# Trailing steps of a graph attention kernel with resident operands, its forward scan in pieces, and its softmax copies on one engine

**Profile.** The page is one execution under the profiler, slowest core; times in us unless marked ns, Lnnn a source line. Parts: engine busy times, 40 slices in busy tenths (PEclk is TensorE's granted clock), DMA queues, the critical chain, the costliest instruction groups (busy, mean ns, idle before and its releaser), DMA issues.

```text
span 2723.6 us, 74380 instructions
## 1 busy us (share of the span) xinstructions
PE 2178.1 (80%) x15819; PEld 1744.0 (64%) x15819; DVE 2003.2 (74%) x5711; ACT 1341.6 (49%) x2995; POOL 1447.7 (53%) x1458
## 2 busy tenths in 40 slices
PE   3268888888888888888888888865288887989895
PEld 2167777777777777777777777764277775444443
DVE  4769999999999999999998777755866667020204
ACT  1057777777787877777877666630100002010101
POOL 4357667666676766676766777720088882000000
PEclk8579999999999989999989999975599998999997
DMA  3454445444444544555544444434177773424241
GB/s 68 56 109 125 122 122 124 123 125 121 124 127 119 126 119 120 126 124 121 124 121 122 119 118 118 116 95 82 30 217 215 213 215 130 189 107 189 112 185 37
DMA packets 395384, 344.08 MB, mean 126 GB/s; under 512 B 284796, under 2 KB 325184, under 8 KB 392639
## 3 DMA queue, kind: packets, MB, share of 16 engines
q1 hardware_dynamic: 252175, 233.47, 31.2%
q0 software_dynamic: 69056, 54.09, 8.9%
q10 hardware_dynamic: 74096, 55.77, 7.3%
HBM read 236.91 MB, written 105.21 MB: 126 GB/s over the span
## 4 chain that ended last, share of the span: by engine, by line
PE 34%; DVE 31%; issue 17%; DVEq 12%; DMA 2%; POOL 2%; ACT 1%; SPq 0%; ACTq 0%; POOLq 0%
PE bank L1071 12%; DVE bufR L1339 7%; PE bank L954 6%; PE bank L942 4%; DVE bufR L1351 4%; DVEq L1508 4%; DVE bufR L1338 3%; PE bank L944 3%; DVE qk L1316 2%; DVE bufR L1346 2%; PE bank L943 2%; DVEq L1339 2%; DVE bufP L1505 1%; DVE bufA L1296 1%; POOL bufA L559 1%
## 5 line engine op out<-in xcount | busy, mean ns | idle before, releaser
L567 POOL DMA_INDIRECT xg<-in_x_dram,idx_slot x800 | 976.7, 1221 | 508.1 <-ACT idx_slot L638 334.9
L942 PE MATMUL bank<-W2c,bufA 128*125 128x192 f32 x1600 | 439.1, 359 | 25.1 <-DVE bufP L1301 23.6
L1339 DVE TENSOR_SCALAR bufR<-iota_pair,mark_mem 125x250 bf16<-125x250 f16 x1424 | 444.7, 376 | 0.0
L954 PE MATMUL bank<-bufR 125*125 125x250 bf16 x1424 | 235.9, 289 | 189.7 <-DVE bufR L1339 112.9
L944 PE MATMUL bank<-Wlv,bufA 128*125 128x128 f32 x1600 | 374.5, 318 | 0.0
L608 POOL TENSOR_TENSOR bufA<-bufR,alpha_em 125x544 f32<-125x544 f32 x224 | 248.7, 1111 | 224.2 <-issue 184.5
L942 PEld LDWEIGHTS bank<-W2c,bufA 128*125 128x125 f32 x1600 | 282.5, 211 | 77.8 <-issue 56.1
L943 PEld LDWEIGHTS bank<-Wlk,bufA 128*125 128x125 f32 x1600 | 314.3, 208 | 0.0
L954 PEld LDWEIGHTS bank<-bufR 125*125 125x125 bf16 x1424 | 153.2, 140 | 237.8 <-issue 142.0
L1037 PE MATMUL bank<-bufA 125*125 125x136 f32 x1792 | 260.3, 289 | 36.5 <-DVE bufP L1505 24.4
L943 PE MATMUL bank<-Wlk,bufA 128*125 128x64 f32 x1600 | 282.9, 261 | 0.0
(11 more groups left out here) (232 smaller groups left out, 3977.6 us busy)
## 6 DMA issues: line engine op xcount, KB each, us to landing
v_table<-bufP SPq DMA_DIRECT2D x200, 272.0 KB
bufR<-v_table SPq DMA_DIRECT2D x112, 272.0 KB, 3.0
bufR<-v_table ACTq DMA_DIRECT2D x112, 272.0 KB, 3.0
alpha_em<-adj SPq DMA_DIRECT2D x9, 3125.0 KB, 11.0
bufA<-adj SPq DMA_DIRECT2D x9, 3125.0 KB, 9.8
bufR<-local_dst SPq DMA_DIRECT2D x224, 125.0 KB, 3.3
adj<-bufR SPq DMA_DIRECT2D x358, 62.5 KB
adj<-bufR ACTq DMA_DIRECT2D x356, 62.5 KB
```

Of the source, the lines that this page charges most:

```text
L567: pool.indirect_dma_start(xg[:, q * G + j, :], None, x, bass.IndirectOffsetOnAxis(ap=idx_slot[:, q, j:j + 1], axis=0)).then_inc(s_x_rows[q ...
L942: pe.matmul(pair_bank(j // 2)[:, j % 2, 0:DK + D], lhsT=hidT[:, q, e], rhs=W2c[:, :], start=True, stop=True)
L954: mm = pe.matmul(bank[4][0:P, t * PW:(t + 1) * PW], lhsT=ohl[:, k, t, j, :], rhs=ohp[:, k, t, j, :], start=(j == 0), stop=(j == JA - 1))
L1339: oh_pair = dve.tensor_scalar(ohp[:, k, t, j, :], iota_pair[0:P, :], pairA[:, bass.ds(2 * m + t, 1), j], None, ALU.is_equal)
```

**Timings so far.**

| what | value |
|---|---|
| time, median of 3 runs | 2722.23 us (2715.65 to 2729.54) |
| the profiled execution | 2725.38 us |
| span of its profile | 2723.6 us |
| VectorE busy | 2003.2 us (74%) |
| TensorE busy | 2178.1 us (80%) |
| trailing steps, first one-hot to first relayout copy | 1817.62 to 1888.68 us |
| relayout, transposes, copies | 1888.68 to 1905.8 us |
| forward scan, backward scan | 1905.93 and 1919.66 us, 13.70 us each |
| first subtraction, last subtraction's end | 1938.87 and 1964.2 us |
| first product of the weighted sum on GpSimd | 1976.70 us |

**Task.**

```python
q = (node_attr @ Wq).reshape(n, H, DQ // H)
...
alpha = jnp.einsum('ehq,qk,ehk->eh', q[dst], Wdot, k)
amax = jax.ops.segment_max(alpha, dst, num_segments=n)
ealpha = jnp.exp(alpha - amax[dst])
denom = jax.ops.segment_sum(ealpha, dst, num_segments=n)
attn = ealpha / denom[dst]
out = jax.ops.segment_sum(attn[..., None] * v, dst, num_segments=n)
return out.reshape(n, DV) @ Wout
```

**Modification.**

- Trailing steps: 23 query blocks are loaded into a place of their own, six (the last time five) after each half of the last two turns of the main loop; the destination rows of 20 steps come in three transfers after the last chunk's edge products, those of the last two steps into the old double buffer. SyncE's loop over the trailing steps is gone. On TensorE and VectorE the steps are unrolled, and VectorE loads the chunk numbers four at a time.
- Forward scan: ScalarE makes all 13 copies from four banks, and the scan runs in five pieces, each behind the copies that it needs.
- Softmax: six pieces instead of four, all copies back on ScalarE from three banks, the clearing of the accumulator on GpSimd, and the first eight value loads on SyncE alone.
- Not shown below: semaphores, and a helper tile of the count that moves to a place of its own.

```diff
@@ -39,7 +39,9 @@
     BUF = 10000
-    PIECES = [(0, 4), (4, 7), (7, 10), (10, 13)]
+    RELAID = [(0, 4), (4, 7), (7, 10), (10, 13)]
+    SCANNED = [(0, 4), (4, 7), (7, 10), (10, 12), (12, 13)]
+    PIECES = [(0, 1), (1, 4), (4, 7), (7, 10), (10, 12), (12, 13)]
     NC = E // GE
@@ -170,7 +172,11 @@
         keep_row, junk_row, late_row = (bufP[0:1, 4900 + 2 * SA * n:4900 + 2 * SA * (n + 1)].bitcast(F32) for n in range(3))
-        away = bufP[0:P, 4900:5400].rearrange("p (t j c) -> p t j c", t=2, j=JA)
+        away = sb("away", [P, 2, JA, P], BF16)
+        q_tail = bufP[:, 9600 - (SB - NC - 1) * QP * DK:9600].rearrange("p (s c) -> p s c", c=QP * DK)
+        dl_tail = [bufA[:, 0:3000].bitcast(BF16).rearrange("p (s e) -> p s e", e=GE),
+                   bufR[:, 4500:6500].bitcast(BF16).rearrange("p (s e) -> p s e", e=GE)]
+        DL_TAIL = [(NC + 2, 4, 0, 0), (NC + 6, 8, 0, 4), (NC + 14, 8, 1, 0)]
         q_now = bufP[:, 9600:9600 + 2 * QP * DK].rearrange("p (k c) -> p k c", k=2)
@@ -472,10 +481,25 @@
                 slot(i, 1, one_pair(i, 0))
+            def tail_blocks(some):
+                for s in some:
+                    b = sp.value_load(walkB[0:1, 1, s:s + 1], min_val=0, max_val=NB - 1)
+                    sp.dma_start(q_tail[:, s - NC - 1, :], q_table[bass.ds(b, 1)][0]).then_inc(s_q_tail, 16)
+
             for i in (IT - 2, IT - 1):
                 slot(i, 0, one_pair(i - 1, 1))
+                tail_blocks(range(NC + 1 + 12 * (i - IT + 2), NC + 7 + 12 * (i - IT + 2)))
                 slot(i, 1, one_pair(i, 0))
+                tail_blocks(range(NC + 7 + 12 * (i - IT + 2), min(SB, NC + 13 + 12 * (i - IT + 2))))
             store(IT - 1, 1)
+            sp.wait_ge(s_edges, done(NC - 1))
+            rows_in_line = local_dst.rearrange("s e -> (s e)")
+            for n, (s, m, home, at) in enumerate(DL_TAIL):
+                sp.dma_start(dl_tail[home][:, at:at + m, :].rearrange("p s e -> p (s e)"),
+                             rows_in_line[s * GE:(s + m) * GE].partition_broadcast(128)).then_inc(s_dl_tail[n], 16)
+            for q in range(2):
+                sp.wait_ge(s_ohT, done(NC + q))
+                load_dl(SB // 2 - 1, q)
             for k in range(2):
@@ -484,12 +508,6 @@
             sp.sem_inc(s_afree, 1)
-            with sp.Fori(IT, SB // 2 - 1) as i:
-                for q in range(2):
-                    next_block(q, 2 * i + q)
-                    next_row(i, q, 2 * i + q)
-            sp.wait_ge(s_q_edges, one_ago(SB - 2))
-            load_q(SB - 1, 1)
             sp.wait_ge(s_taken, NPAIR + 2)
@@ -505,7 +523,10 @@
             sp.wait_ge(s_sub, len(PIECES))
-            with sp.Fori(0, SB // NV) as i:
+            for u in range(NV):
+                c = sp.value_load(walkB[0:1, 0, u:u + 1], min_val=0, max_val=NC - 1)
+                sp.dma_start(v_ring[:, u, :], v_table[bass.ds(c, 1)][0]).then_inc(s_values_ld[u], 16)
+            with sp.Fori(1, SB // NV) as i:
                 for u in range(0, NV, 2):
@@ -597,8 +618,9 @@
             pool.sem_inc(s_weighted, NV)
-            pool.wait_ge(s_eTc, CG - CG // 2)
-            pool.wait_ge(s_eTa, CG // 2)
+            pool.wait_ge(s_sub, len(PIECES))
+            pool.memset(acc, 0.0).then_inc(s_acc0, 1)
+            pool.wait_ge(s_eTa, CG)
             with pool.Fori(0, SB // NV) as i:
@@ -772,19 +794,18 @@
             for r in range(CH):
-                act.wait_ge(s_alpha, NC + r + 1)
+                act.wait_ge(s_alpha, NC + 9 + r)
                 act.dma_start(not_last[r * H:(r + 1) * H, :], pens[2, r * CE:(r + 1) * CE].partition_broadcast(H)).then_inc(s_not_last, 16)
-            for k in range(1, CG, 2):
+            for k in range(CG):
                 act.wait_ge(s_alT, k + 1)
                 act.copy(al[:, k * GE:(k + 1) * GE].rearrange("c (p j) -> c j p", j=G),
-                         bank[1][:, 0:GE].rearrange("c (j p) -> c j p", j=G)).then_inc(s_ala, 1)
+                         bank[4 + k % 4][:, 0:GE].rearrange("c (j p) -> c j p", j=G)).then_inc(s_ala, 1)
...
                 for k in range(a, b):
-                    if k % 2 == 1:
-                        act.wait_ge(s_eT, k + 1)
-                        act.copy(by_row(alpha_em)[:, k], bank[5][0:P, :].rearrange("p (j r h) -> p j r h", j=G, r=CH)).then_inc(s_eTa, 1)
+                    act.wait_ge(s_eT, k + 1)
+                    act.copy(by_row(alpha_em)[:, k], bank[4 + k % 3][0:P, :].rearrange("p (j r h) -> p j r h", j=G, r=CH)).then_inc(s_eTa, 1)
@@ -792,7 +813,7 @@
             weights(*PIECES[-1])
-            with act.Fori(0, SB // NV) as i:
+            with act.Fori(1, SB // NV) as i:
                 for u in range(1, NV, 2):
@@ -955,14 +976,17 @@
-            def q_edges(i, k, s, o=bank[0]):
+            def q_products(k, s, block, o=bank[0]):
                 pe.wait_ge(s_ohT, done(s))
-                pe.wait_ge(s_q_now[k], 16 * i + 16)
                 for j in range(G):
...
                         mm = pe.matmul(o[0:P, j * DK:(j + 1) * DK], lhsT=ohT[:, k, j * P:(j + 1) * P],
-                                       rhs=q_now[0:P, k, t * DK:(t + 1) * DK], start=(t == 0), stop=(t == QP - 1))
+                                       rhs=block[:, t * DK:(t + 1) * DK], start=(t == 0), stop=(t == QP - 1))
                 mm.then_inc(s_q_edges, 1)
+
+            def q_edges(i, k, s, o=bank[0]):
+                pe.wait_ge(s_q_now[k], 16 * i + 16)
+                q_products(k, s, q_now[0:P, k, :], o)
@@ -996,17 +1020,19 @@
             pe.wait_ge(s_hidc, done(NC - 1))
-            with pe.Fori(IT, SB // 2) as i:
-                for q in range(2):
-                    pe.wait_ge(s_qk, 2 * i + q - 1)
-                    q_edges(i, q, 2 * i + q, bank[1 - q])
+            pe.wait_ge(s_qk, NC - 1)
+            q_edges(IT, 0, NC, bank[1])
+            pe.wait_ge(s_q_tail, 16 * (SB - NC - 1))
+            for s in range(NC + 1, SB):
+                pe.wait_ge(s_qk, s - 1)
+                q_products(s % 2, s, q_tail[0:P, s - NC - 1, :], bank[1 - s % 2])
             for k in range(CG):
-                pe.wait_ge(s_relaid, 1 + sum(k >= b for a, b in PIECES))
-                if k >= 2:
-                    pe.wait_ge(s_ala if k % 2 else s_alc, k // 2)
+                pe.wait_ge(s_relaid, 1 + sum(k >= b for a, b in RELAID))
+                if k >= 4:
+                    pe.wait_ge(s_ala, k - 3)
                 for j in range(G):
-                    mm = pe.transpose(bank[k % 2][:, j * P:(j + 1) * P], relaid[:, k, j].rearrange("p r h -> p (r h)"), ident[0:P, 0:P])
+                    mm = pe.transpose(bank[4 + k % 4][:, j * P:(j + 1) * P], relaid[:, k, j].rearrange("p r h -> p (r h)"), ident[0:P, 0:P])
                 mm.then_inc(s_alT, 1)
@@ -1021,10 +1047,10 @@
                 for k in range(a, b):
-                    if k >= 2:
-                        pe.wait_ge(s_eTa if k % 2 else s_eTc, k // 2)
+                    if k >= 3:
+                        pe.wait_ge(s_eTa, k - 2)
                     for j in range(G):
-                        mm = pe.transpose(bank[4 + k % 2][0:P, j * CHH:(j + 1) * CHH], al[:, k * GE + j:(k + 1) * GE:G], ident[:, :])
+                        mm = pe.transpose(bank[4 + k % 3][0:P, j * CHH:(j + 1) * CHH], al[:, k * GE + j:(k + 1) * GE:G], ident[:, :])
                     mm.then_inc(s_eT, 1)
@@ -1413,35 +1434,50 @@
             drop(one_pair(IT - 1, 1))
-            one_hot(IT, 0, NC)
-            with dve.Fori(IT, SB // 2 - 1) as i:
-                for q in range(2):
-                    one_hot(i + q, 1 - q, 2 * i + q + 1)
-                    alpha(2 * i + q, 2 * NC, bank[1 - q])
-            one_hot(SB // 2 - 1, 1, SB - 1)
-            for q in range(2):
-                alpha(SB - 2 + q, 2 * NC, bank[1 - q])
+
+            def chunks_of(s):
+                return nc.values_load_multi_w_load_instructions(walkB[0:1, 0, s:s + 4], engines=[mybir.EngineType.DVE], min_val=0, max_val=NC - 1)[1]
+
+            def tail_row(s):
+                for n, (first, m, home, at) in enumerate(DL_TAIL):
+                    if first <= s < first + m:
+                        dve.wait_ge(s_dl_tail[n], 16)
+                        return dl_tail[home][0:P, at + s - first, :]
+                dve.wait_ge(s_dl[s % 2], 16 * (IT + 1 if s < NC + 2 else IT + 2))
+                return dl[0:P, s % 2, :]
+
+            def tail_one_hot(s):
+                row = tail_row(s)
+                dve.wait_ge(s_q_edges, two_ago(s))
+                dve.tensor_scalar(ohT[:, s % 2, :], row, iota_col[0:P, :], None, ALU.is_equal).then_inc(s_ohT, 1)
+
+            tail_one_hot(NC)
+            c = chunks_of(NC)
+            for s in range(NC, SB):
+                if s + 1 < SB:
+                    tail_one_hot(s + 1)
+                scores(s, c[s % 4], 2 * NC, bank[1 - s % 2])
+                c_now = c[s % 4]
+                if s % 4 == 3 and s + 1 < SB:
+                    c = chunks_of(s + 1)
+                add_scores(s, c_now)
```

(41 more changed lines are left out.)

**Predicted.** Three changed stretches of one serial path, with nothing beside them to hide a gain or loss, set the time: 12 us from trailing steps, 9 from the scan and 10 from the softmax's end make 31 us, so 2691 us, range 2679 to 2706.

**Outcome.** New time over old: 0.9851, so faster.

The changed kernel takes 2682.32 us (2674.82 to 2691.7, 4 runs) against 2723.98 us (2715.65 to 2729.54, 4 runs): a ratio of 0.9851, 95% interval 0.9803 to 0.9899, or 41.7 us less. The profiled execution took 2689.23 us, with a span of 2687.4 us: 36.2 us less than the span of before.

The account below looks back on a forecast made before the run.

Parts of the forecast that it names:

- Trailing steps: The 24 steps after the main loop, 71 us before: 22 steps ending near 1876 us, 12 us gained.
- A step without waits: One trailing step with rows and blocks resident and chunk numbers loaded four at a time: about 2.0 us instead of 2.96.
- The crowding of SyncE's queue: 23 block loads in the main loop's last four slots: 1.05 us each, 24 us in all, SyncE free for about half.
- rows and last blocks: Loads for the trailing steps, expected to land near 1831 us, with the main loop itself held little.
- Scan: Forward scan starting behind the first four copies, 7.6 us after the relayout began, ending at 21.7 instead of 31: 9 us gained.
- End of the softmax: Subtractions and the way to GpSimd's first product, which started 12.5 us after the last subtraction: 10 us gained.
- The subtractions: At the end of the softmax: 2 us less, without copies between them.
- the sum: Whole kernel: gains of 12 us (trailing steps), 9 (scan) and 10 (end of the softmax) make 31 us, giving 2691 us.
- The way to slower: Crowded SyncE queue stalls main loop 24 us, steps gain 9, scan nothing, end 10: about 2727 us; chance of slower 0.02.

**Why the prediction was right, and what it left out.**

The forecast was 2691 us, 31 us less, and the kernel came to 2682.32 us, 41.7 us less. The direction and the range (2679 to 2706) held. The main cause of the measured gain is what was forecast, three stages of one serial path made shorter (trailing steps 9.1 us, relayout and forward scan 9.9, end of the softmax 9.5): in the traces 28.9 us up to the product at which the chain of before entered the weighted sum (1976.70 us before; the first product after is at 1947.82). On top of it comes a fourth gain that the forecast had no term for, 12.8 us in the weighted sum, which is a matter of where VectorE's code stands and not of what the change does. In that trace 5.5 us are given back later, at a lower granted clock, which leaves the 36.2 us between the two spans; that 28.9 and 12.8 come to just the 41.7 us between the medians is chance. The range didn't need the fourth gain: without it the kernel would have come near 2695 us, an estimate from 2682.32 and 12.8.

**Trailing steps: right in kind, 12 us forecast, 9.1 measured.** A step without waits was put at 2.0 us; 22 steps measured 2.0 us each. The crowding of SyncE's queue was seen too: 23 loads at 1.05 us were priced at 24 us, about half of it hidden beside the main loop; they took 23.4, and the rows were asked for 12.5 us after the trailing steps began. The mis-sized part is what comes behind the queue: rows and last blocks were expected to land near 1831 us, and the blocks did so (issued by 1829.0, 1.9 us to land), but the rows stand behind them in the queue, were asked for at 1829.52 us and took 5.6 us more to land, so the steps went on only at 1835.10. With the same block loads spread over six turns of the loop instead of two the wait for rows fell from 15.9 to 3.1 us and the trailing steps from 62.0 to 50.6 us, and the kernel took 2673.41 us, though the rows' transfer took 6.7 us there. So the late issue made the wait, not a slow transfer. Size and noise: the trailing steps of before took 71.1 us in its own trace and 68.7 and 70.4 in two other runs with the same steps, so the 9.1 us are known to some 2 us.

**Scan: right, 9 us forecast, 9.9 measured.** The forecast said that ScalarE alone gains nothing on the copies and that the gain comes from starting the scan behind the first four, 7.6 us after the relayout began, with relayout and scan at 21.7 us instead of 31. They measured 21.1 instead of 31.0, with the scan 6.3 us after the relayout began. The copies took 0.92 us each, against the 1.05 us of a single one that was counted with.

**End of the softmax: right, 10 us forecast, 9.5 measured.** The subtractions got 1.5 us shorter (2 forecast). From the last subtraction to the products on the chain it took 12.5 us before and 4.5 after (5 forecast), 8.0 us less. The forecast took the 12.5 us to end at the first product, but 1976.70 us is a later one: the first began at 1974.42, 10.2 us after the last subtraction. So 5.7 us are an earlier first product. The other 2.3 us come from the kernel before, where VectorE cleared the accumulator until 1976.9 us and began its one-hots only then, behind the first product at 1974.42; with the scan and the softmax changed and the trailing steps as before the weighted sum took 292.9 us instead of 295.2.

**The step that failed is the sum.** It held that the gain is made up of the three stages and took the weighted sum as untouched. The loop of the weighted sum is the same code, but a turn of it took 4.98 us instead of 5.21, some 0.23 us on each of 55 turns. Counted from that product on the chain it took 292.9 us before and 280.1 after, 12.8 us less. Three runs isolate it. With the trailing steps put back, so that VectorE's loop stood where it was before within one instruction, a turn took 5.20 us although everything else of the change was in place. With the trailing steps alone changed, a turn took 4.97 us and the weighted sum 282.5 us instead of 295.2. And with 209 instructions that are never executed put ahead of the loop in the kernel before, on VectorE only, a turn took 4.98 us, the weighted sum 283.3 us and the whole kernel 2718.6 us against 2726.99 (ratio 0.9965, 0.9945 to 0.9985). So the unrolled trailing steps paid twice: 9.1 us by themselves, and 12 to 13 us by moving the code behind them.

**What stays open.** Two places were slow (815 and 816 instructions ahead of the loop) and two fast (1026 and 1027). What it is about the place that costs the time, and at which places it would cost more, no run tells. The lower clock at the end of the trace was not tested; the same stage took 454.0 us before, 459.5 after and 454.6 to 457.3 in four other runs. The four timed runs of the changed kernel spread over 17 us.

**The way to slower did not come.** It was that the crowded queue stalls the main loop by all 24 us. The main loop ended at 1816.98 us with the loads in it and at 1817.62 us before: the delay fell on the rows of the trailing steps alone.

**What to carry to other kernels.**

Loads that are moved ahead of a stage still need time in the queue that issues them: add up value load and issue for each, about 1.0 us here (23.4 us for 23), and spread them over as many turns as that takes, or the loads behind them in the queue come late, and by their own transfer later still. A loop with the same instructions can change its pace when code ahead of it grows or shrinks, as one did here; before a gain is put down to a change, compare a turn of the loops that it did not touch, and move the code alone to see what that is worth.

**What the runs showed of the hardware.**

- A loop on VectorE took 5.20 us a turn at one place of the instruction stream and 4.98 us at another, with the same instructions of the same durations. The Trainium skill (Runtime: NRT & Kernel Launch, Instruction fetch mechanics) says that fetching is hidden behind the pace of issue, and that a taken branch costs time if its target lies outside the two blocks of 256 instructions that are held. By that, a short loop like this one should not care where it stands; here it did, by 4%, and the measurement decides. Where the blocks begin and end in these programs no run shows.
- A branch over 209 instructions on VectorE cost 1.8 us: backward scan and carry, the stage that it stands in, took 21.0 us instead of 19.2.
- Four values loaded in a row on VectorE held up the next instruction by 1.28 us, where one load by itself had held it up by some 0.71 us (15.7 us in 22 waits).
- 500 KB of rows, asked for in one transfer, landed 5.6 us after their issue in the changed kernel and 6.7 us after it in the run with the block loads spread; a block of 48 KB landed 1.9 us after its issue.
- 13 copies of 128x500 out of PSUM on ScalarE took 0.92 us each back to back, 1.05 us when one stood alone.
